# Self-attention: where the value products of the last head quad stand in TensorE's order

**Trace summary.** One profiled execution on the slowest core, in us unless ns is written; L12 is line 12 of the kernel. 1 busy time (PEld: TensorE's weight loads), 2 busy tenths in 40 slices (PEclk: granted clock), 3 DMA queues, 4 the chain that ended last, 5 costly groups with the idle time before them and its releaser, 6 DMA issues. The chain is left out here.

```text
span 3465.1 us, 48788 instructions
## 1 busy us (share of the span) xinstructions
PE 2595.6 (75%) x16078; PEld 1953.8 (56%) x16078; DVE 2112.6 (61%) x4167; ACT 1250.9 (36%) x2611; POOL 683.0 (20%) x935
## 2 busy tenths in 40 slices
PE   6975968888869497862888387879697796976364
PEld 4843445555558276762888266447574475745363
DVE  4757368888864676542666366775556754643464
ACT  0411258788822043211222033457123472211231
POOL 1021012222220012106222301210102210100543
PEclk7988989999979788965999688999899998985686
DMA  1011032332210001013221101000100001000432
GB/s 33 1 55 69 0 83 65 71 76 51 50 58 1 15 1 34 0 61 137 87 79 55 59 4 43 19 13 1 33 1 19 1 2 57 1 7 25 141 125 61
DMA packets 77247, 146.44 MB, mean 42 GB/s; under 512 B 13969, under 2 KB 46729, under 8 KB 75657
## 3 DMA queue, kind: packets, MB, share of 16 engines
q1 hardware_dynamic: 72457, 131.51, 12.5%
q0 software_dynamic: 4608, 12.59, 1.2%
HBM read 83.18 MB, written 27.26 MB: 32 GB/s over the span
## 5 line engine op out<-in xcount | busy, mean ns | idle before, releaser
L1365 DVE TENSOR_REDUCE neg<-ps 128x1 f32<-128x1024 f32 x256 | 312.8, 1222 | 95.7 <-PE ps L1256 89.1
L299 PE MATMUL ps<-w2h,hh 128*128 128x256 f32 x896 | 273.9, 306 | 90.4 <-DVE hl L293 63.5
L299 PE MATMUL ps<-xh,w1h 128*128 128x512 f32 (+2 forms) x704 | 257.8, 366 | 83.5 <-ACT hw L2676 28.1
L1317 ACT ACTIVATE x_rows<-ps,neg 128x1024 f32<-128x1024 f32 x256 | 286.0, 1117 | 41.3 <-DVE neg L1365 39.2
L300 PE MATMUL ps<-w2l,hh 128*128 128x256 f32 x896 | 263.6, 294 | 0.0
L301 PE MATMUL ps<-w2h,hl 128*128 128x256 f32 x896 | 263.0, 294 | 0.0
L300 PE MATMUL ps<-xl,w1h 128*128 128x512 f32 (+2 forms) x704 | 251.3, 357 | 0.0
L301 PE MATMUL ps<-xh,w1l 128*128 128x512 f32 (+2 forms) x704 | 250.1, 355 | 0.0
L299 PEld LDWEIGHTS ps<-w2h,hh 128*128 128x128 f32 x896 | 183.1, 204 | 104.5 <-issue 97.1
L293 DVE TENSOR_TENSOR hl<-hw,hh 128x320 fp32r<-128x320 f32 (+3 forms) x304 | 223.0, 734 | 10.4
L1256 PE MATMUL ps<-kst,qst 128*128 128x512 f32 x512 | 190.3, 453 | 52.2 <-ACT x_rows L1317 27.5
(11 more groups left out here) (356 smaller groups left out, 5932.1 us busy)
## 6 DMA issues: line engine op xcount, KB each, us to landing
qst<-q_high SPq DMA_DIRECT2D x128, 64.0 KB, 2.0
qst<-QT SPq DMA_DIRECT2D x128, 64.0 KB, 2.0
kst<-x_rows SPq DMA_DIRECT2D x64, 128.0 KB, 2.4
kst<-KT SPq DMA_DIRECT2D x64, 128.0 KB, 2.4
w1s<-in_L_ffn_c_fc SPq DMA_DIRECT2D x8, 1024.0 KB, 6.1
w2s<-in_L_ffn_c_proj SPq DMA_DIRECT2D x8, 1024.0 KB, 8.6
w1s<-in_L_ffn_w SPq DMA_DIRECT2D x8, 1024.0 KB, 6.8
w2s<-in_L_ffn_w SPq DMA_DIRECT2D x8, 1024.0 KB, 9.6
```

Of the source, the lines that this page charges most:

```text
L299: pe.matmul(out, lh, rh, start=start, stop=False)
L1317: act.activation(pr[:, n % 3, :], k.ps[:, 2 * (n % 2):2 * (n % 2) + 2, :].rearrange("p a n -> p (a n)"), ACT.Exp, bias=neg[:, n % 2:n % 2 ...
L1365: dve.tensor_reduce(neg[:, n % 2:n % 2 + 1], k.ps[:, 2 * (n % 2):2 * (n % 2) + 2, :], AX.XY, ALU.max, negate=True).then_inc(max_done, 1)
```

**Starting point.**

| what | value |
| --- | --- |
| time, median of 3 runs (lowest to highest) | 3469.09 us (3469.07 to 3475.32) |
| the profiled execution: its own time, its span | 3466.95 us, 3465.1 us |
| TensorE, VectorE, ScalarE, GpSimd busy over the span | 75%, 61%, 36%, 20% |
| stretch 454 to 958 us, which holds the 256 steps: TensorE, VectorE, ScalarE, GpSimd busy | 421.88, 422.02, 407.44, 137.73 us of 504 |

**Task.**

```python
q = jnp.einsum('bsc,hcd->bhsd', xn, wq)
k = jnp.einsum('btc,hcd->bhtd', yn, wk)
v = jnp.einsum('btc,hcd->bhtd', yn, wv)
a = jax.nn.softmax(jnp.einsum('bhsd,bhtd->bhst', q, k) * D ** (-0.5), axis=-1)
mask = (jnp.arange(t)[None, :] > jnp.arange(s)[:, None]).astype(a.dtype)
a = a * mask                       # causal=True: after the softmax
o = jnp.einsum('bhst,bhtd->bhsd', a, v)
```

**Modification.** Only the order of TensorE's instructions changes. For the quad before, the first piece of the values stays behind the turn of head 1. The second and third piece, which stood behind the turns of heads 2 and 3, now stand in front of scores(n + 2) in the steps of heads 2 and 3. In order, a quad was `S T i | S T v0 | S T v1 | S T v2` and is `S T i | S T v0 | v1 S T | v2 S T` (S scores, T turn, i inverse, v a piece of values). No instruction is added or removed, and the last quad, behind the loop, is as it was.

```diff
                 for n in range(ALL):
+
+                    if n >= HG and head(n) >= 2:
+                        values(quad(n) - 1, head(n) - 1)
                     if n + 2 < ALL:
                         scores(n + 2)
                     turn(n)
                     if n >= HG:
                         if head(n) == 0:
                             turn_inverse(quad(n) - 1)
-                        else:
-                            values(quad(n) - 1, head(n) - 1)
+                        elif head(n) == 1:
+                            values(quad(n) - 1, 0)
                 turn_inverse(NQ - 1)
```

**After the run.** Run time stayed within half a per cent, up by 0.35%.

The changed kernel takes 3483.33 us (median of 11 runs, 3476.73 to 3494.51), the kernel before, run beside it, 3471.97 us (11 runs, 3464.17 to 3477.32): ratio 1.0035, 95% interval 1.0023 to 1.0047, so 11 to 12 us slower. The two profiled executions lie 21.0 us apart (spans 3465.1 and 3486.1 us), more than the medians: the one of before is at the low end of its runs, the one of after near the upper end of its own.

The account below looks back on a forecast made before the run. No single engine was taken to bound the stage; loops between TensorE, VectorE and ScalarE set the pace. Third pieces cost 13.6 us, less some 5 us, leaving 8 us slower: 3477 us, range 3462 to 3488 us.

Parts of the forecast that it names:

- the sum: Third pieces in row blocks 0 to 3, 1.7 us a group, times 8 groups 13.6 us; less some 5 us, 8 us slower.
- The waits of TensorE for the exponential, 27.5 us: Ahead of the scores, TensorE waits 27.5 us in 53 places; the most the change could win, many out of its reach.
- the chain maximum, reciprocal, mask, next turn: Behind head 3's scores: maximum, far copy, reciprocal, GpSimd's spread and mask, next quad's first turn; third piece in front pushes it.
- 0.57 us for a piece of this length: Third piece of two chunks: 0.57 us to the next start, worked out from neighbouring rows; the chain is pushed by its length.
- this chain binds: From head 3's scores to the next quad's first turn: no slack, so TensorE stands idle at the mask after the third piece.
- 13.6 us in all: Cost of third pieces in row blocks 0 to 3 over 8 groups, before some 5 us is taken off.
- The 11.7 us of waits for the mask: TensorE's waits for GpSimd's mask in the kernel before, 11.7 us, read as showing that the chain binds.
- the quad the forecast read: Head 3's scores start at 600.27, maximum at 601.04, reciprocal at 602.65, mask ends at 604.04, next first turn at 603.97.
- the other side: Second piece fills waits behind head 1's turn, earlier scores feed VectorE: half of 27.5 us back, 3456 us; chance 0.15 faster.
- 13.6 us less 5: Third-piece cost of 13.6 us, less some 5 us for VectorE's split steps and waits that get filled; leaves 8 us slower.
- 1.7 before its deduction: Third pieces of row blocks 0 to 3 in one group: 0.57 + 0.28 + 0.57 + 0.28 = 1.7 us.
- The steps in which VectorE splits operands and holds everything up anyway: Steps where VectorE splits the next operands; with waits that do get filled, the reason for taking off some 5 us.

**Why the prediction was right, and where its reason was not.**

**The direction and about the size: right.** The forecast was 3477 us, 8 us slower; measured were 3483.33 us beside 3471.97 us for the kernel before. That the size came so near is partly luck, as the sum shows below.

**The main cause is the order.** The change puts the second piece of the values directly behind the first, ahead of scores that were free to start. With TensorE's clock held at full in both orders by added transposes that nobody reads, the new order took 3466.14 us and the old 3458.29 us, 7.9 us apart of the 11 to 12. In the traces of these two the stretch from the first to the last maximum is 503.2 against 494.2 us, and VectorE's wait for scores 75.1 against 66.1 us: the same 9 us. Measured from first head to first head, row blocks 1 and 2, where the two pieces are longest, lose 7.0 us of it: the scores start behind 48 matmuls with the values in place of 24, and the maximum behind them waits 1.19 us in place of 0.54. Sorted by head, VectorE's wait ahead of the maxima of each quad's first head, whose scores stand behind the first two pieces, grew from 32.7 to 52.7 us; ahead of the other three heads it fell from 33.4 to 22.4 us.

**The waits of TensorE for the exponential, 27.5 us, as the most the change could win: right as a bound.** They were 28.5 us after. None of them stood in row blocks 1 to 4, where the long pieces run; in the quad of block 1 that was read, the buffer was free 0.31 us before TensorE reached the scores. Ahead of the steps into which pieces were moved there were 11.3 us, and 4.0 of them were filled; in the steps of head 0 the same wait grew by 4.8 us. A sum of waits says nothing of where in the order they stand.

**The third piece, ahead of the scores in head 3's step, pushes the chain maximum, reciprocal, mask, next turn: right as far as the next turn.** With the clock held, these scores, the reciprocal and the next quad's first turn all came 0.42 to 0.43 us later in a quad of row block 1; the forecast had 0.57 us for a piece of this length.

**The step that failed: this chain binds, so TensorE then idles at the mask and the third piece is paid at its full length, 13.6 us in all, while the second piece costs nothing.** The 11.7 us of waits for the mask, taken as the sign that the chain binds, all stand in row blocks 4 to 7, while the sum is over the pieces of blocks 0 to 3. In the quad the forecast read, the timeline row that ends at 604.04 holds two masks; the one that the turn needs ended at 603.59, and TensorE idled 0.03 us for it. In the new order the wait for the mask fell from 14.6 to 11.9 us; TensorE stood 0.57 us for a far copy instead, and the maximum after that came only 0.11 us late. Moving the third piece alone cost 6.7 us in the trace (5 us in time, not told from zero), 3.9 of them in blocks 2 to 5, where the delays of the four pieces priced at 13.6 us show. Moving the second alone, which the sum left out and the other side counted as a gain, cost 17.1 us (14 us in time).

**Why the sum came near all the same: luck in part.** With both moved the price is 9.1 us, less than for the second alone, since the third piece then fills a place where TensorE would stand 0.64 us for a far copy. So 13.6 us less 5 came near it with the wrong pieces priced: at full clock a later group took 63.3 in place of 62.1 us, 1.2 us, where the forecast had 1.7 before its deduction.

**What the forecast left out: the granted clock.** The profile of the new order shows 16 spells at 1.2 GHz in the stage behind its first 10 us, that of the old order 4; at the start of each of 7 groups four steps took 8.3 in place of 7.4 us. Filling TensorE's idle places took 0.0040 of the time from the new order (ratio 1.0035 to 0.9995, 14 us) and 0.0031 from the old (11 us). The difference, 3 us, is the part of the loss that the clock would bear; the intervals of these ratios are 0.0009 to 0.0013 wide to each side, so it is not told from zero. Moving only the short pieces of the last three row blocks brought 5 of the 7 spells into its profile, and no loss in the times (3464.9 us, ratio 0.9995); its profiled execution lost 5.6 us in the stage and won 7.6 us outside it, so these times do not settle the price of the short pieces. The 21 us between the two profiles therefore say more of the clock than the medians do.

**The steps in which VectorE splits operands and holds everything up anyway, taken off the sum: half right.** At full clock the block that holds them lost 0.9 us over 8 groups; without the filling it lost 8.2 us in the profiles, much of it at half clock.

**What to carry to other kernels.**

Work that fills waits belongs where the timeline shows the waiting engine idle in that very place; the sum of a wait over a stage does not say where. In this kernel, TensorE, which runs its matmuls in program order and feeds VectorE, did best with its spare work in even portions: two portions put together made VectorE wait, though TensorE's own work was the same. Before you judge a moved piece by a table, ask which later instruction its delay must show at: here it is the maximum two steps on, which the table books under the next row block. Before two orders are compared by one profile each, look at the granted clock in the same steps: a trace can differ by twice what the medians do.

**What the runs showed of the hardware.**

Work that nobody reads made the kernel faster: 238 added transposes, in places where TensorE idled, held the granted clock of the stretch at 1.00 (0.98 without) and took the kernel before from 3468.19 to 3458.29 us. In these profiles the clock fell to 1.2 GHz where TensorE waited briefly but often, in the short steps of the last row blocks (scores then took 1.19 in place of 0.73 us), and behind stops of 2.2 us; with only the short pieces moved it fell at the start of 5 of 7 groups and not at the other 2.
